# Scores and values two slots later in the attention pipeline of a two-layer block

### What does this kernel compute?

```python
xn = _layernorm(x)
# attention
q, k, v = heads(xn @ Wq.T), heads(xn @ Wk.T), heads(xn @ Wv.T)   # 16 heads of 8
q, k = _apply_rotary(q, cos, sin), _apply_rotary(k, cos, sin)
scores = einsum('bhqd,bhkd->bhqk', q, k) * scale
scores = where(causal, -inf, scores)
attn = softmax(scores)
out_a = einsum('bhqk,bhkd->bhqd', attn, v).reshape(B, T, C) @ Wo.T
# FFN
top1 = argmax(xn @ gate_W.T + gate_b)
base = xn @ wi_W.T + wi_b
for i in range(8):
    lora = (xn @ lora_A[i].T) @ lora_B[i].T
    out_f = out_f + (top1 == i) * (relu(base + lora) @ wo_W.T + wo_b)
x = x + out_a + out_f
```

### What was edited?

The scores of sequence `t` start in slot 7 where they started in slot 5, and every later unit of scores, exponentials and values moves by two slots too: value blocks stand in slots 2, 7, 12 and 17 where they stood in 0, 5, 10 and 15. The maxima already were two slots late (`SHIFT`) and stay. The key projection moves from slot 2 to 3, the low-rank transposes from 7 to 8, the value projection from 9 to 10, three of the four hidden-layer beginnings and both of their ends by one or two slots, and the second FFN matmuls are dealt to slots 15, 16, 18, 19 and 0 of the next turn. ScalarE's copies of the value results and the stores of the head rows move from slots 4 to 17 to slots 5 to 19. On SyncE the four pair swaps of the rotary embedding go ahead of the maxima's DMA.

```diff
-        BEGUN_AT, HIDDEN_AT = {3: 0, 6: 1, 11: 2, 12: 3}, {8: (0, 1), 13: (2, 3)}
+        BEGUN_AT, HIDDEN_AT = {5: 0, 6: 1, 11: 2, 13: 3}, {9: (0, 1), 14: (2, 3)}
...
-        FFN_AT = {14: FFN[0:3], 16: FFN[3:5], 17: FFN[5:9], 18: FFN[9:12], 19: FFN[12:16]}
+        FFN_AT = {15: FFN[0:4], 16: FFN[4:5], 18: FFN[5:9], 19: FFN[9:13], 0: FFN[13:16]}
...
-        def quad_of(j, t, u, on):
-
-            return (t, j - 1, on[3]) if j else (u, 3, on[4])
+        def score_unit_of(k, t, u, on):
+
+            if k < SHIFT:
+                return u, 2, UN - SHIFT + k, 1, on[4]
+            j, n = divmod(k - SHIFT, UN)
+            return (t, j - 1, n, j % 2, on[3]) if j else (u, 3, n, 0, on[4])
...
# SyncE
                 a, t, u, v = s.back(1), s.back(3), s.back(4), s.back(5)
+                if on[1]:
+                    swap_pairs(sp, a, 0)
+                    swap_pairs(sp, a, 1)
                 if on[3]:
                     sp.wait_ge(mT_ok, t.i + 1)
...
                 if on[1]:
-                    swap_pairs(sp, a, 0)
-                    swap_pairs(sp, a, 1)
                     store_parts(sp, a, 0)
...
# ScalarE
-            COPIED_AT, STORED_AT = (4, 6, 11, 16), (5, 7, 12, 17)
+            COPIED_AT, STORED_AT = (5, 10, 13, 18), (6, 11, 14, 19)
...
-                    j, n = divmod(k, UN)
-                    seq, q, live = quad_of(j, t, u, on)
+                    seq, q, n, buf, live = score_unit_of(k, t, u, on)
...
-                    if k == 16 and on[4]:
+                    if k == 17 and on[4]:
                         store_recip(u)
...
-                    if k in (1, 2) and on[1]:
-                        side = k - 1
+                    if k in (1, 3) and on[1]:
+                        side = k // 2
...
-                    if k == 7 and on[1]:
+                    if k == 8 and on[1]:
                         act.wait_ge(low_ps, a.i + 1)
...
# TensorE
-                if k == 2 and on[1]:
+                if k == 3 and on[1]:
                     pe.matmul(G[1][:, :], prm("wk"), xnT[:, :], start=True, stop=True).then_inc(k_ps, 1)
...
-                if k == 7 and on[1]:
+                if k == 8 and on[1]:
                     pe.wait_ge(top_chain.sem, top_chain.steps * (a.i + 1))
...
-                if k == 9 and on[1]:
+                if k == 10 and on[1]:
                     pe.wait_ge(lowT_ok, a.i + 1)
...
-                for i, c in FFN_AT.get(k, ()) if on[1] else ():
+                seq, live = (a, on[1]) if k else (m, on[2])
+                for i, c in FFN_AT.get(k, ()) if live else ():
...
-                    j, n = divmod(k, UN)
-                    seq, q, live = quad_of(j, t, u, on)
                     mseq, unit, mlive = max_unit_of(k, m, t, on)
                     if mlive:
                         maxima(mseq, *divmod(unit, UN))
+                    seq, q, n, buf, live = score_unit_of(k, t, u, on)
                     if live:
                         scores(seq, q, n)
-                    general(k, a, t, v, on)
-                    if n == 0:
+                    general(k, a, m, t, v, on)
+                    if k >= SHIFT and n == 0:
+                        j = (k - SHIFT) // UN
                         seq, q, live = value_quad_of(j, t, u, on)
                         for kb in range(NT) if live else ():
                             values(seq, q, kb, (j + 1) % 2)
# VectorE
-                    if k == 0 and on[2]:
+                    if k == 1 and on[2]:
                         xm = resid[:, bass.ds(m.i * S, S)]
...
-                    if k == 10 and on[1]:
+                    if k == 11 and on[1]:
                         dve.wait_ge(v_ps, a.i + 1)
```

More of the change, by code:

```diff
@@ L969, in turn @@
                         banks = score_banks(UN * (4 * seq.i + q) + n)
-                        nc.scalar.activation(E[:, j % 2, 1024 * n:1024 * n + 1024], banks[:, :, :].rearrange("p b c -> p (b c)"),
+                        nc.scalar.activation(E[:, buf, 1024 * n:1024 * n + 1024], banks[:, :, :].rearrange("p b c -> p (b c)"),
                                              ACT.Exp, scale=SCALE).then_inc(exp_ok, 1)
@@ L1101, in values, with general @@
                     mm.then_inc(av_ps, 1)
-            def general(k, a, t, v, on):
+            def general(k, a, m, t, v, on):
                 if k == 0 and on[1]:
@@ L1169, in general @@
                     mm.then_inc(wo_ps, 1)
-                for i, c in FFN_AT.get(k, ()) if on[1] else ():
+                seq, live = (a, on[1]) if k else (m, on[2])
+                for i, c in FFN_AT.get(k, ()) if live else ():
                     if i == 0:
-                        pe.wait_ge(hid_ok, NC * a.i + c + 1)
+                        pe.wait_ge(hid_ok, NC * seq.i + c + 1)
                     if i == c == 0:
-                        pe.wait_ge(v_ok, a.i + 1)
+                        pe.wait_ge(v_ok, seq.i + 1)
                     mm = pe.matmul(X[:, i * P:(i + 1) * P], hid[:, c, i * P:(i + 1) * P],
```

### What does the profiler show before the change?

One profiled execution on the slowest core, in us unless ns is written; L12 is line 12 of the kernel. 1 busy time (PEld: TensorE's weight loads), 2 busy tenths in 40 slices (PEclk: granted clock), 3 DMA queues, 4 the chain that ended last, 5 costly groups with the idle time before them and its releaser, 6 DMA issues.

```text
span 1290.7 us, 25466 instructions
## 1 busy us (share of the span) xinstructions
PE 1127.7 (87%) x10270; PEld 675.8 (52%) x10286; DVE 776.1 (60%) x1589; ACT 592.3 (46%) x802; POOL 506.2 (39%) x476
## 2 busy tenths in 40 slices
PE   2999999999998548999999999999999999997764
PEld 1576676676676324445545545545545545543322
DVE  2867767768754318666666755765765765655400
ACT  0534434434432101555555655665565665554361
POOL 0435335335334444542552562462363364350000
PEclk9999999999999769899999999999999999997686
DMA  5000000000000043334534433533533533542112
GB/s 185 17 10 17 9 9 17 9 9 17 1 2 1 22 90 74 82 89 92 122 91 108 109 105 90 126 97 82 125 104 83 118 107 95 102 114 66 35 54 59
DMA packets 83182, 88.53 MB, mean 69 GB/s; under 512 B 11495, under 2 KB 65784, under 8 KB 82936
## 3 DMA queue, kind: packets, MB, share of 16 engines
q1 hardware_dynamic: 68520, 61.58, 21.1%
q10 hardware_dynamic: 14544, 25.32, 5.7%
HBM read 43.28 MB, written 34.41 MB: 60 GB/s over the span
## 4 chain that ended last, share of the span: by engine, by line
PE 41%; DVE 12%; DMA 5%; issue 3%; ACT 2%; POOL 1%; SPq 1%; POOLq 0%; DVEq 0%
PE l_AVB L1098 14%; PE l_MB L1038 7%; DVE l_negmax L1221 6%; PE l_TB L1081 4%; DMA l_Q<-l_mT 3%; PE l_MB L1056 3%; PE l_X L1175 3%; PE l_G L1153 3%; DVE l_negmax L1226 2%; PE l_TB L1056 2%; DVE l_negmax L1223 2%; PE l_G L1167 1%; PE l_X L1144 1%; PE l_G L1124 1%; PE l_G L1126 1%
## 5 line engine op out<-in xcount | busy, mean ns | idle before, releaser
L970 ACT ACTIVATE l_E<-l_TB 128x1024 f32<-128x1024 f32 x310 | 317.7, 1025 | 319.6 <-PE l_TB L1056 319.5
L1221 DVE TENSOR_REDUCE l_negmax<-l_MB 128x2 f32<-128x1024 f32 x124 | 151.7, 1223 | 73.6 <-PE l_MB L1056 72.9
L1098 PE MATMUL l_AVB<-l_E,l_V 128*16 128x512 f32 (+3 forms) x2048 | 179.6, 499 | 2.8 <-ACT l_E L970 2.8
L1223 DVE TENSOR_REDUCE l_negmax<-l_MB 128x2 f32<-128x768 f32 x124 | 118.7, 957 | 78.9 <-PE l_MB L1056 78.9
L1038 PE MATMUL l_MB<-l_K,l_Q 48*128 48x512 bf16 x992 | 123.9, 308 | 38.8 <-DVE l_negmax L1221 12.7
L1226 DVE TENSOR_REDUCE l_negmax<-l_MB 128x4 f32<-128x1024 f32 x62 | 75.9, 1225 | 124.2 <-PE l_MB L1056 124.2
L1081 PE MATMUL l_TB<-l_Q,l_K 51*128 51x512 bf16 x992 | 123.3, 306 | 29.7 <-DMA l_Q<-l_mT 22.9
L908 POOL TENSOR_SCALAR l_mparts<-l_negmax 128x64 bf16<-128x64 f32 x16 | 6.2, 388 | 327.3 <-DVE l_negmax L1226 327.3
L1038 PEld LDWEIGHTS l_MB<-l_K,l_Q 48*128 48x128 bf16 x992 | 33.7, 94 | 168.4 <-DVE l_negmax L1221 80.6
L884 POOL TENSOR_TENSOR l_rope<-l_rope,consts_sb 128x1024 f32<-128x1024 f32 x32 | 75.3, 2353 | 111.5 <-DMA l_rope<-l_rope 111.5
L1098 PEld LDWEIGHTS l_AVB<-l_E,l_V 128*16 128x16 f32 x2048 | 58.3, 105 | 112.0 <-issue 93.6
(11 more groups left out here) (178 smaller groups left out, 2360.3 us busy)
## 6 DMA issues: line engine op xcount, KB each, us to landing
head_rows<-l_avs ACTq DMA_DIRECT2D x64, 256.0 KB, 2.7
qk_parts<-l_parts SPq DMA_DIRECT2D x32, 384.0 KB, 3.7
l_Q<-qk_parts SPq DMA_DIRECT2D x192, 64.0 KB
l_K<-qk_parts SPq DMA_DIRECT2D x192, 64.0 KB
l_rope<-l_rope SPq DMA_DIRECT2D x64, 128.0 KB, 2.1
resid<-x SPq DMA_DIRECT2D x16, 256.0 KB, 2.8
l_heads<-head_rows SPq DMA_DIRECT2D x16, 256.0 KB, 3.7
l_normed<-recip_rows ACTq DMA_DIRECT2D x16, 256.0 KB, 3.3
```

The costliest lines, as they stand in the source:

```text
L970: nc.scalar.activation(E[:, j % 2, 1024 * n:1024 * n + 1024], banks[:, :, :].rearrange("p b c -> p (b c)"), ACT.Exp, scale=SCALE).then_inc ...
L1098: mm = pe.matmul(AVB[32 * h:32 * h + VW, kb * P:S], V[:, t.par, kb, 4 * q + h, :], E[:, buf, c:c + w], start=(kb == 0), stop=(kb == NT - 1))
L1221: last = red(negmax[:, m.par, 3, h:h + 2], banks[:, :, :], AX.X, ALU.max, negate=True)
L1223: red(negmax[:, m.par, 2, h:h + 2], banks[:, :, 0:384], AX.X, ALU.max, negate=True)
```

### How long did it take before?

| what | value |
|---|---|
| median of 3 runs | 1293.35 us (1288.67 to 1294.41) |
| the profiled execution | 1292.53 us, its span 1290.7 us |
| TensorE matmul / weight load busy | 1127.7 us (87%) / 675.8 us (52%) |
| VectorE / ScalarE / GpSimd busy | 776.1 / 592.3 / 506.2 us |
| mean granted TensorE clock | 0.939 of full speed |
| chain that ended last, largest shares | TensorE 41%, VectorE 12%, DMA 5% |

### What happened to the run time?

Slower: a run takes 4.3% more time than it did.

The changed kernel takes 1348.51 us (median of 4 runs, 1341.01 to 1355.10) against 1293.88 us for the kernel before (median of 4): a ratio of 1.043, 95% interval 1.0401 to 1.0459. It is slower.

A forecast was written before the change was run, and what follows sets the result against it. TensorE was taken to set the pace in layer 2's steady part, so only its waits and clock counted. Saving 2.5 us in about 14 turns, 35 us, gave 1258 us, between 1244 and 1281; faster 0.86, same 0.08, slower 0.06.

The forecast's parts named there:

- the sum of the forecast: Layer 2: most of the wait and slow value blocks go, 2.5 us in about 14 turns, 35 us; nothing elsewhere.
- the strongest way to the other side: SyncE: later head rows delay K 2 us; new wait and slow clock cost 3.5 us a turn, about 1307 us; slower 0.06.
- The wait for the maxima rows: TensorE, first scores of a sequence wait for negated maxima DMAed into Q: 16 times, 22.9 us; most was to go.
- the narrow margin that was forecast: Between transposed maxima and scores: 3.9 us of added TensorE work less 1.9 us later maxima narrowly beats the 1.48 us wait.
- 3.9 and 1.9: 3.9 us: two slots of TensorE work before the scores; 1.9 us: maxima leaving later behind the pair swaps on SyncE.
- The gain of 2.5 us a turn: TensorE in layer 2: expected saving per turn out of 2.9 us for wait and slow value block together.
- The slow clock behind a wait: TensorE: after the 1.48 us wait the value block takes 3.74 us instead of 2.35, about 1.4 us a turn.

### Why was the prediction wrong?

**The main cause.** Of the four stores of attention results ("head rows") that ScalarE issues in a turn, the second completes a sequence. The change puts it four slots later, in slot 11, and SyncE loads all head rows of that sequence ahead of the Q and K stacks (queries and keys) of another one. So the loads of K go out late, and K comes too late for the next turn's first maxima: 102.8 us of waits on TensorE in 15 turns, against one of 10.9 us before. With only the loads of the head rows moved behind the store of the key parts, the changed kernel took 1276.66 us, 0.9906 of the kernel before. With only that one store four slots later, the kernel before took 1375.52 us, 1.0668. Both directions name the same step, so this is shown. The time that SyncE stands waiting for the head rows is not the price: it was 213.9 us in the changed kernel and 101.5 us with the pair swaps put back behind the maxima's DMA, which was no faster at 1355.40 us.

**The step that failed: the sum of the forecast, 2.5 us won in each of 14 turns, put the later head rows at nothing.** They stood only as the strongest way to the other side, under a chance of 0.06 for slower. The mechanism was named rightly there; whether it would come about was not worked out, though the trace of the kernel before had what it takes. In one of its turns the last K issue was over at 827.55 us, 34.6 us after the first maxima, and the next turn's first maxima came 47.6 us after the first ones (two rows of maxima, then two stretches of 1 us, whose last two numbers are the busy share of the DMA engines and GB/s):

```profile
792.97 0.39 PE l_MB L1038 x2
...
840.57 0.39 PE l_MB L1038 x2
```

```profile
835.00:836.00 1.00, 1.00 (x17) 0.72 (x17) 1.00 (x3) 0.16 (x1) 0.00 (x0) 1.00 0.46 143
836.00:837.00 1.00, 1.00 (x12) 0.40 (x14) 0.93 (x2) 1.00 (x2) 0.00 (x0) 1.00 0.02 7
```

The DMA engines fell nearly silent at 836 us, so K was there by then, some 4.5 us before it was needed, an estimate. The forecast itself wanted the turn to be 2.5 us shorter, which leaves about 2 us. At the head rows there was hardly anything to spare: the store went out at 808.17 us, such stores took a median of 2.7 us to land, and SyncE issued the loads at 810.72 us. The change alone makes this store 5.5 us later: with the head rows' loads moved, so that no slow clock precedes it, it went out 20.7 us after the first maxima instead of 15.2 us. That is more than the 2 us left. In the turn of the changed kernel from 712.7 us, with the slow clock at its start, the loads of the head rows went out 24.5 us after the first maxima instead of 17.8 us, and the last K issue was over after 42.9 us instead of 34.6 us. Lateness was the rule here and not the exception.

**The price put on that way, 3.5 us a turn against 2.5 won, was too low and of the wrong kind.** It was taken as a fixed lateness of 2 us with a slow clock behind it. It is a closed loop: later maxima make later values, later head rows and later K. Its length, 53.0 us in the turn from 712.7 to 765.7 us of the changed kernel, is the length of the turn. From SyncE's issues of the head rows' loads, eight turns before took (953.71 - 575.72) / 8 = 47.2 us each, seven turns after (942.29 - 577.68) / 7 = 52.1 us. That is 4.9 us a turn lost, where that way had a net 1 us.

**The wait for the maxima rows: right.** It was to go, and it went; the scores' wait of 22.9 us in 16 is no longer among TensorE's waits. The pair swaps ahead of the maxima's DMA did not bring it back, and with the swaps put back behind it the changed kernel took 1355.40 us, no better. Where the K wait rules, every turn also has more time to land those rows, so the changed kernel alone does not prove the narrow margin that was forecast. The kernel with the head rows' loads moved does: its K wait is down to the one at the start and 0.6 us, and the scores' wait is absent there too. In one turn of it the maxima's DMA went out 7.0 us after the first maxima, and the scores began 11.3 us after them. Before, that was 4.3 us and, without the wait of 1.48 us, 6.5 us. So 4.7 us were gained and 2.7 us lost, where the forecast had 3.9 and 1.9: both terms were too small, and their difference of 2.0 us came out right.

**The gain of 2.5 us a turn: there, but hidden.** With the copy and store of the last quarter of a sequence's head rows in slots 8 and 9 instead of 10 and 11, one and two slots behind its value block as in the kernel before, the changed kernel took 1256.53 us, 0.9723 of the kernel before and inside the range that was forecast for the change. Eight turns in it took (928.13 - 570.18) / 8 = 44.7 us each, 2.5 us less than the 47.2 us before. That this is the forecast's figure is partly luck: a turn without the K wait took 43.6 us, 3.6 us less, and the K waits that are left, 19.1 us in 8 besides the one at the start, give some of it back. So the two slots of lateness that came from the shift could be carried; the two that came from the later copy could not. The loop is still close.

**The slow clock behind a wait: right.** In the changed kernel TensorE stands 7.8 us, the granted clock falls to 0.50, and the value block behind takes 4.23 us instead of 2.28.

### What carries over to other kernels?

When work is moved later, follow its product to the queue that carries it on, and list what stands behind it there in program order: an engine that issues DMAs in order and waits for one of them delays the rest, however long the rest has been ready. Then close the loop: add up the path from a step of one turn to the same step of the next, landings included, and compare it with the turn that is hoped for, not with the turn as it is. A copy or store on such a path is best put as early as its own engine can take it; two slots of needless lateness cost 7% here.

### What did the runs show of the hardware that was not expected?

Some of the same transfers took longer in the changed kernel, where their issues came closer together. From the store of the key parts to the first K issue the time was 4.6 to 7.8 us in the turns of the kernel before between 575 and 960 us, where the store went out 1.5 to 1.8 us after the last Q issue, and 6.4 to 10.2 us in those of the changed kernel, where it went out within 0.1 us of it. The broadcast load of the reciprocals went from a median of 3.3 to 8.3 us and the store of the output from 6.2 to 8.8 us; in one turn of the changed kernel they are issued at 754.8 and 755.6 us, together with the last K loads, and the DMA engines are 94% busy from 757 to 761 us. Others landed sooner than before: the store of the reciprocals went from 6.1 to 3.6 us and that of the head rows from 2.7 to 2.0 us. The Trainium skill, DMA: Bandwidth & Descriptors, Issuing engines are not separate DMA queues, says that DMAs started by different engines run on the same 16 DMA engines and interleave. The longer landings here fit that, but no run took one of the transfers away, so how much of the longer landing is this stays open.
